# Order of the first loads and of the first query copies in a fused LayerNorm, attention and MLP layer

## The diff under test

The input's halves are issued by SyncE and ScalarE at the same time, the early weights behind the first half on SyncE's queue. Three small columns (`colc`) and the first chunk of `bd` are computed by GpSimd instead of VectorE. ScalarE copies the queries in block order (`qjh`) first, then in plain order (`qnh`).

```diff
--- before.py
+++ after.py
@@ -251,6 +251,10 @@
 
             return ps_o if i < LT - 1 else ps_b[:, what]
 
+        def load_x(eng, n, landed):
+
+            eng.dma_start(base[:, n:n + 2], x[n * P:(n + 2) * P].rearrange("(t p) f -> p t f", p=P)).then_inc(landed, 16)
+
         def load_diagonal(eng, a, x):
 
             for g in range(2):
@@ -278,9 +282,10 @@
         with nc.Block() as block:
             @block.sync
             def _(sp):
-                for n, d_x in ((0, d_x0), (2, d_x1)):
-                    sp.dma_start(base[:, n:n + 2], x[n * P:(n + 2) * P].rearrange("(t p) f -> p t f", p=P)).then_inc(d_x, 16)
-
+                load_x(sp, 0, d_x0)
+                sp.dma_start(ew[:], early).then_inc(d_early, 16)
+
+                sp.wait_ge(d_x0, 16)
                 sp.wait_ge(d_x1, 16)
                 sp.dma_start(traw[:], toep_raw).then_inc(d_toep, 16)
                 sp.dma_start(lw[:], late).then_inc(d_late, 16)
@@ -323,6 +328,9 @@
                 nc.gpsimd.memset(sel[:].rearrange("p x h a d -> p (x h a d)").bitcast(F32), 0.0).then_inc(c_sel, 1)
                 nc.gpsimd.memset(qbd[:].rearrange("p s r q -> p (s r q)").bitcast(F32), 0.0).then_inc(c_qbd0, 1)
                 pool.wait_ge(d_early, 16)
+                for n, e in enumerate((E_TL, E_TR)):
+                    nc.gpsimd.tensor_scalar(colc[:, n:n + 1], ew[:, e:e + 1], ew[:, E_NLO:E_NLO + 1], None, ALU.mult).then_inc(c_col, 1)
+                nc.gpsimd.tensor_scalar(colc[:, 2:3], col(COL_ER), col(COL_EL), col(COL_BK), ALU.subtract, ALU.add).then_inc(c_col, 1)
                 nc.gpsimd.tensor_copy(m4h[:], ew[:, E_M4:E_M4 + J]).then_inc(c_m4, 1)
                 nc.gpsimd.tensor_copy(m8h[:], ew[:, E_M8:E_M8 + HG]).then_inc(c_m8, 1)
                 nc.gpsimd.tensor_copy(ident16[:], ident).then_inc(c_id, 1)
@@ -335,8 +343,7 @@
                 pool.wait_ge(c_m4, 1)
                 pool.wait_ge(c_m8, 1)
                 pool.wait_ge(c_qn, 1)
-
-                pool.wait_ge(c_bd0, 1)
+                spread_heads(nc.gpsimd.tensor_tensor, 0).then_inc(c_bd0, 1)
                 spread_heads(nc.gpsimd.tensor_tensor, 1).then_inc(c_bd, 1)
 
                 pool.wait_ge(c_bqh, 1)
@@ -678,11 +685,6 @@
                 nc.vector.memset(eps[:], LN_EPS).then_inc(c_eps, 1)
                 nc.vector.memset(vrow[:, :, :, D:VW], 1.0).then_inc(c_po, 1)
                 nc.vector.memset(ps_o, 0.0).then_inc(c_po, 1)
-                dve.wait_ge(d_early, 16)
-                for n, e in enumerate((E_TL, E_TR)):
-                    nc.vector.tensor_scalar(colc[:, n:n + 1], ew[:, e:e + 1], ew[:, E_NLO:E_NLO + 1], None, ALU.mult).then_inc(c_col, 1)
-                nc.vector.scalar_tensor_tensor(out=colc[:, 2:3], in0=col(COL_ER), scalar=col(COL_EL), in1=col(COL_BK),
-                                               op0=ALU.subtract, op1=ALU.add).then_inc(c_col, 1)
                 for n in range(LT):
                     if n % 2 == 0:
                         dve.wait_ge((d_x0, d_x1)[n // 2], 16)
@@ -713,11 +715,9 @@
                 for y0, y1, e in ((0, YL, E_TL), (YL, YLEN, E_TR)):
                     nc.vector.scalar_tensor_tensor(out=toep[:, y0:y1], in0=traw[:, y0:y1], scalar=ew[:, e:e + 1],
                                                    in1=tlow[:, y0:y1], op0=ALU.subtract, op1=ALU.subtract).then_inc(c_toepl, 1)
-                dve.wait_ge(c_m8, 1)
+
+                dve.wait_ge(c_qj, 1)
                 dve.wait_ge(c_qn, 1)
-                spread_heads(nc.vector.tensor_tensor, 0).then_inc(c_bd0, 1)
-
-                dve.wait_ge(c_qj, 1)
                 nc.vector.scalar_tensor_tensor(out=qjl[:], in0=ps[:, Q_BANK].rearrange("p (b j) -> p j b", j=J), scalar=col(COL_BQ), in1=qjh[:],
                                                op0=ALU.add, op1=ALU.subtract).then_inc(c_qjl, 1)
                 dve.wait_ge(b_hi, 1)
@@ -747,7 +747,7 @@
 
             @block.scalar
             def _(act):
-                act.dma_start(ew[:], early).then_inc(d_early, 16)
+                load_x(act, 2, d_x1)
                 act.wait_ge(c_eps, 1)
                 nc.scalar.activation(warm[:, 0:1], eps[:], ACT.Sqrt)
                 act.wait_ge(c_stats, 2)
@@ -763,8 +763,8 @@
                 nc.scalar.activation(tlow[:, 0:YL], traw[:, 0:YL], ACT.Identity, bias=colc[:, 0:1], scale=lo).then_inc(c_toep, 1)
                 nc.scalar.activation(tlow[:, YL:YLEN], traw[:, YL:YLEN], ACT.Identity, bias=colc[:, 1:2], scale=lo).then_inc(c_toep, 1)
                 act.wait_ge(q_full, 1)
+                nc.scalar.activation(qjh[:], ps[:, Q_BANK].rearrange("p (b j) -> p j b", j=J), ACT.Identity, bias=col(COL_BQ), scale=1.0).then_inc(c_qj, 1)
                 nc.scalar.activation(qnh[:], ps[:, Q_BANK], ACT.Identity, bias=col(COL_BQ), scale=1.0).then_inc(c_qn, 1)
-                nc.scalar.activation(qjh[:], ps[:, Q_BANK].rearrange("p (b j) -> p j b", j=J), ACT.Identity, bias=col(COL_BQ), scale=1.0).then_inc(c_qj, 1)
                 act.wait_ge(k_full, 1)
                 act.wait_ge(c_col, 3)
                 nc.scalar.activation(kh[:, KL:KW], ps[:, K_BANK], ACT.Identity, bias=col(COL_BK), scale=1.0).then_inc(c_kh, 1)
```

## The program it belongs to

```python
xn = layernorm(x)                                   # x: 512 x 128 per core
q, k, v = (heads(xn @ W.T + b) for W, b in ...)     # 16 heads of 8
dist = clip(arange(L)[None, :] - arange(L)[:, None], -64, 8) + 64
attn = softmax((q @ k.T + einsum('bhld,lrd->bhlr', q, dist_emb[dist])) * 8 ** -0.5)
x = x + (attn @ v) @ Wo.T + bo + ffn(xn)            # ffn: 64 inputs, each with 16 hidden units of its own
```

## Where the time went without the edit

| | |
|---|---|
| time, median of 3 | 89.85 us (89.61 to 89.9) |
| profiled execution: time / span of slowest core (0) | 89.86 / 88.2 us |
| spans of the 8 cores | 87.2 to 88.2 us |
| busy: TensorE, VectorE, ScalarE, GpSimd | 73.8, 57.0, 53.9, 50.6 us |
| input, 2 x 128 KB, both on SyncE's queue: issue to landing, median | 3.4 us |
| early weights, 203.5 KB, ScalarE's queue: issue to landing | 3.3 us |
| late weights, 440 KB, SyncE's queue | 4.3 us |

### Its profile

How to read it: one execution, slowest core, us unless ns; L and a number is a source line. 1 busy time by engine, 2 the same in 40 slices (tenths; PEclk the granted TensorE clock), 3 DMA queues, 4 the chain that set the end, 5 groups by cost and what they waited for, 6 DMA issues and landing times.

```text
span 88.2 us, 4151 instructions; the slowest of 8 cores (87.2 to 88.2 us)
## 1 busy us (share of the span) xinstructions
PE 73.8 (84%) x1671; PEld 48.5 (55%) x1671; DVE 57.0 (65%) x122; ACT 53.9 (61%) x74; POOL 50.6 (57%) x52
## 2 busy tenths in 40 slices
PE   2998978889679989998889999888989878898430
PEld 1333544444256875677667577656657656767310
DVE  3187579997999786868898668898756631200230
ACT  2317797399777578676667694484634667764200
POOL 6970244999999999999979829998000000000000
PEclk9999999999995799999999999999999999999998
DMA  0728014585230000000000000000000000110001
GB/s 0 212 41 255 14 59 110 161 199 177 50 86 8 0 0 8 0 7 0 8 4 7 1 7 0 12 0 0 7 1 7 0 8 0 51 46 0 0 0 30
DMA packets 4161, 3.48 MB, mean 39 GB/s; under 512 B 816, under 2 KB 4016, under 8 KB 4144
## 3 DMA queue, kind: packets, MB, share of 16 engines
q1 hardware_dynamic: 3104, 2.30, 9.7%
q10 hardware_dynamic: 1040, 0.93, 4.0%
HBM read 2.23 MB, written 0.98 MB: 36 GB/s over the span
## 4 chain that ended last, share of the span: by engine, by line
PE 51%; DVE 22%; issue 14%; ACT 5%; DMA 4%; DVEq 1%; ACTq 0%
PE ps L492 13%; DVE mcol L737 13%; PE ps L400 8%; PE ps L465 5%; PE ps L418 5%; PE ps L478 4%; DMA ew<-early 4%; PE ps L453 3%; ACT prob L829 2%; DVE mrow L657 2%; PE ps L536 2%; DVE oT L669 2%; PE ps L556 1%; PE ps L522 1%; PE ps L568 1%
## 5 line engine op out<-in xcount | busy, mean ns | idle before, releaser
L737 DVE TENSOR_REDUCE mcol<-ps 128x1 f16<-128x512 f32 x64 | 41.2, 686 | 9.5 <-PE ps L418 9.1
L829 ACT ACTIVATE prob<-ps 128x1024 f32<-128x1024 f32 x32 | 32.4, 1025 | 18.3 <-PE ps L478 11.4
L492 PE MATMUL ps<-prob,vrow 128*16 128x128 f32 x512 | 17.5, 273 | 0.8 <-ACT prob L829 0.5
L276 POOL TENSOR_TENSOR bq<-bqc,m4h 128x512 f16<-128x512 f16 x16 | 16.1, 1033 | 0.0
L400 PE MATMUL ps<-kh,bd 64*128 64x24 f16 (+32 forms) x126 | 13.1, 281 | 2.6 <-DVE mcol L737 2.3
L492 PEld LDWEIGHTS ps<-prob,vrow 128*16 128x16 f32 x512 | 12.5, 97 | 2.6 <-issue 1.6
L542 PE MATMUL ps<-idle 128*128 128x512 f16 x25 | 8.1, 475 | 1.6 <-DVE idle L677 1.6
L366 POOL TENSOR_TENSOR relu<-relu 128x1024 f32<-128x1024 f32 (+2 forms) x6 | 8.7, 1454 | 1.2 <-POOL relu L362 0.5
L796 ACT ACTIVATE relu<-s_in,lw 128x256 f32<-128x256 f32 x16 | 8.9, 592 | 0.0
L465 PE MATMUL ps<-qbd,kst 64*128 64x64 f16 x224 | 8.5, 195 | 0.3 <-PE ps L465 0.3
L269 POOL TENSOR_TENSOR bd<-qnh,m8h 128x512 f16<-128x512 f16 x7 | 7.2, 1034 | 2.1 <-DVE bd L269 2.1
(11 more groups left out here) (86 smaller groups left out, 71.0 us busy)
## 6 DMA issues: line engine op xcount, KB each, us to landing
lw<-late SPq DMA_DIRECT2D x1, 440.0 KB, 4.3
base<-x SPq DMA_DIRECT2D x2, 128.0 KB, 3.4
qbd<-q_heads_hi SPq DMA_DIRECT2D x8, 32.0 KB
kst<-keys_hi ACTq DMA_DIRECT2D x4, 64.0 KB, 2.4
qbd<-mrow SPq DMA_DIRECT2D x16, 1.0 KB
out<-base SPq DMA_DIRECT2D x4, 64.0 KB, 1.6
traw<-toep_raw SPq DMA_DIRECT2D x1, 224.0 KB, 3.0
ew<-early ACTq DMA_DIRECT2D x1, 203.5 KB, 3.3
```

What stands on the lines that cost most here:

```text
L276: return op(to[:, b0:b1], frm.unsqueeze(3).broadcast_to(shape), m4h[:].unsqueeze(1).unsqueeze(1).broadcast_to(shape), ALU.mult)
L492: m = nc.tensor.matmul(ps_o[32 * (h % 4):32 * (h % 4) + VW, h // 4 * P:(h // 4 + 1) * P], vrow[:, rt, h], prob[:, lt % 2, rt, :, h], start ...
L737: nc.vector.tensor_reduce(mcol[:, k // GC, u % 2, s, u // 2:u // 2 + 1], ps[:, PLAN["max", 2 * k + n][0]], AX_X, ALU.max, negate=True).the ...
L829: nc.scalar.activation(dst, src, ACT.Exp, scale=SCALE).then_inc(e_done, 1)
```

## Timing with the edit

Slower: a run takes 2.1% more time than it did.

The changed kernel took 91.62 us (median of 4 runs, 91.01 to 91.87) against 89.73 us before (89.39 to 89.9). The ratio is 1.0209, 95% interval 1.0159 to 1.026. Times here are medians of all executions; ratios leave out those in which a die was slowed by a lower clock.

What follows compares the result with a forecast made beforehand. The serial chain to the first maximum was taken as what the change can shorten, VectorE's maxima and later TensorE setting the pace after it. Input and transposes 0.5 plus new order 0.3: 89.85 - 0.8 = 89.05 us, range 88.5 to 89.6 us.

Steps and rivals of the forecast that it cites:

- the way to the first maximum: Serial chain from input to first base product: first maximum near 13.65 us instead of 14.49 us, 0.8 us earlier.
- the input would land some 1.5 us earlier: Input load: one 128 KB transfer lands near 3.3 us instead of about 4.9 us; statistics start some 1.5 us earlier.
- would let through only part of that: Idle products before the transposes: 0.4 us of 1.5 us arrive, perhaps 0.1 us more from the transposes' cadence.
- the new order of the copies: Query copies to first maximum: block order first starts the selection 0.6 us sooner; the new order gives 0.3 us.
- The transfers of queries and keys follow the same events and should not bind.: Transfers of queries and keys, around the first maximum: claimed not to bind, with no time charged.
- The route to slower that it named: Clock drop, as on core 0 from 26 to 32 us, strikes the slowest core longer: end near 90.2 us; slower 0.05.

## Looking back

### Why the prediction was wrong

The forecast was 89.05 us, faster by 0.8 us; measured were 91.62 us, slower by 1.9 us (ratio 1.0209).

- **What it had right: the way to the first maximum.** It said that the input would land some 1.5 us earlier, that TensorE's 19 idle products (on zeros, ahead of the transposes) would let through only part of that, and that the new order of the copies would gain 0.3 us more. The statistics started 1.24 us earlier on the slowest core (3.64 us, before 4.88 us), and the median first maximum came 1.1 us earlier (13.42 us, before 14.52 us). With the copies put back alone the median was 14.00 us: 0.5 us of the gain are the input's and GpSimd's, and the swapped copies add 0.6 us on top of them. Swapped alone in the kernel before, the copies gain nothing (14.54 us). Over the eight cores the transposes started at 7.7 us, before 8.4 us (medians), but on the slowest core the idle products let nothing through: one started 0.43 us behind the other until the clock rose, at 7.1 us instead of 5.7 us, and 0.21 us from then on, so they ended at 8.57 us instead of 7.89 us and the transposes started at 8.41 us, before 8.32 us. Not in the sum: behind the last exponential the kernel is 0.5 us shorter, with the copies put back too (8.3 us, before 8.75 us; medians). Why isn't shown.
- **The step that failed: "The transfers of queries and keys follow the same events and should not bind."** The forecast put these transfers at nothing. The events were the same, but the 128 KB write of the queries' high parts met something that the sum did not hold. It took 3.0 to 3.8 us to land on the eight cores instead of 1.7 to 1.9 us, and SyncE does everything behind it in turn, so the first exponential started 11.3 to 13.2 us behind the first maximum instead of 10.2 to 10.3 us. That ate the 1.1 us and 0.7 us more at the median of the cores; on the slowest core the first exponential came 2.3 us later (27.05 us, before 24.75 us).
- **The main cause** is the order of ScalarE's two query copies (block order first, plain order second). With it put back alone, and all else left as changed, the kernel took 89.16 us, ratio 0.9873 (0.979 to 0.9956); with it swapped alone in the kernel before, ratio 1.0201 (1.0108 to 1.0294). The copy that releases the queries' write came one copy (0.6 us) later, and TensorE's code, which the other copy releases, ran one copy earlier.
- **How it costs:** a 16 KB fetch of TensorE's code moved from 0.7 to 0.9 us behind the write into the write. It is one packet, recorded for 0.9 to 1.7 us. Of the write's 128 packets 120 passed it, and eight, as many as one of the 16 DMA engines has to move, were held: the first of them started within 0.02 us of the fetch's end on every one of the 24 cores traced with the copies swapped and TensorE's instruction count unchanged. With the copies swapped but the fetch moved ahead by 140 more instructions, the write was quick again on all 16 cores traced (1.79 to 2.04 us to the first read behind it, 3.16 to 3.93 us with the change as it stands). So the later issue by itself is not what makes the write slow. The total of those two kernels (ratios 1.0453 and 1.0154) did not come back: in the first the products put in to move the fetch took 4.36 us and put off all behind them; in the second a fetch hit another transfer on one core, and behind the first exponential the kernel took about 1 us longer, as it does with such products in the kernel without the swap (ratio 1.0108). Up to the first exponential the second did come back: 23.95 us at the median, against 25.45 us with the change and 24.76 us before. So that the fetch holds the write is shown packet by packet, and that taking it away restores the stretch up to the first exponential is shown; that it restores the total is not.
- **A second meeting on the slowest core.** On it and three more cores the write of the queries' low parts was late too: its sixteenth landing count came 0.97 to 1.77 us behind the fifteenth, with the next 16 KB fetch ahead of that fifteenth count, and these cores lost most (12.3 to 13.2 us from first maximum to first exponential, the other four 11.3 to 11.8 us). That this fetch held it is read from the counts, not from single packets.
- **The route to slower that it named**, a clock drop on the slowest core, was there, but behind the late scores: TensorE idles for about 3 us before it can start them, and then the granted clock falls. Busy time by stage, core 0 after (stretch, length, engines, clock, DMA share, GB/s), the kernel before from 20 to 26 us first:

```profile
20.00:26.00 6.00, 4.71 (x76) 2.44 (x76) 5.45 (x10) 4.90 (x10) 6.00 (x7) 1.00 0.42 107
...
20.00:26.00 6.00, 3.13 (x44) 1.33 (x44) 4.72 (x9) 3.69 (x8) 6.00 (x7) 1.00 0.37 101
26.00:32.00 6.00, 4.92 (x106) 3.56 (x106) 4.04 (x7) 3.53 (x5) 6.00 (x7) 0.63 0.24 54
32.00:38.00 6.00, 5.92 (x154) 4.28 (x148) 3.57 (x7) 4.78 (x6) 6.00 (x7) 0.80 0.02 3
```

  After, all eight cores fell to the lower level (0.5, that is 1.2 GHz) somewhere between 25 and 35 us; before, only core 0 did, and with the copies put back alone only one core. But the slowest core's distance from first to last exponential is 54.7 us in both, so the late start, not the clock, carries its loss.

The Trainium skill, "DMA: Bandwidth & Descriptors", sections "Queues, rings and completion order" and "Why a DMA increments its semaphore by 16 and not by 1", says that queues share the same 16 DMA engines, which turn between them packet by packet, and that only the sixteenth engine's count means landed. The records agree on the counts: 15 of 16 in by 13.55 us on core 0, 1/16 of the packets waiting and the last count at 15.13 us. Turns packet by packet do not explain why none of the eight went while the fetch was not yet recorded (0.24 us on that core).

### What to carry to other kernels

A transfer on the critical path is as late as its slowest DMA engine, and TensorE's code came through the same DMA engines here: before moving work of one engine against a transfer of another, look in the DMA view for instruction packets around that transfer, and reckon where both will lie afterwards. An early copy is not only worth what waits for it; the copy that it pushes back has its own chain, here a write, reads and another write in turn, and the longer chain should go first. Some 130 more short instructions in place of five idle products cost 1.1%, more than the 0.9% that was forecast for the change under study, so such a probe is judged by the stretch that it is meant to test.

### What was not expected of the hardware

- A code fetch held up one engine's packets even where it was recorded as starting 0.1 to 0.96 us behind the write's first packet: none of that engine's eight had gone. So the engine seems taken before the record of the fetch begins; what it does then isn't shown.
- 75 short products (32 weight columns, 128 columns) into one column group took 4.36 us, 58 ns each; 76 of the same size going round the four column groups took 1.25 us on core 0, 16 ns each.
- SyncE's issue of one transfer took 1.42 us instead of 0.30 us on core 0 after (15.63 us), while an 8 KB code fetch ran (15.41 to 16.89 us). On cores 4 and 7 an issue took 1.25 and 0.90 us, and there too it ended 0.15 to 0.16 us behind the end of such a fetch. Which engine's code it was isn't shown.
